# Row loads issued during the projection, and four score banks in the first steps of three attention layers

**Trace summary.** The page is one execution under the profiler, slowest core; times in us unless marked ns, Lnnn a source line. Parts: engine busy times, 40 slices in busy tenths (PEclk is TensorE's granted clock), DMA queues, the critical chain, the costliest instruction groups (busy, mean ns, idle before and its releaser), DMA issues.

```text
span 1014.9 us, 25468 instructions
## 1 busy us (share of the span) xinstructions
PE 786.9 (78%) x8620; PEld 566.7 (56%) x8620; DVE 653.7 (64%) x1786; ACT 528.4 (52%) x1139; POOL 423.2 (42%) x648
## 2 busy tenths in 40 slices
PE   4988989887428999987996428888866738888897
PEld 1566666674316777765774316656544426565565
DVE  3688888968436777746208547778768836675520
ACT  3434444426424666674546516667745826665453
POOL 6656666657531222224437601111134833334442
PEclk8889898987957999998998857999985969999799
DMA  6711111002486566511212774666100686671124
GB/s 156 212 37 47 47 46 46 2 1 68 111 209 106 108 115 119 92 26 55 71 42 70 205 138 83 105 112 108 35 2 0 195 227 143 155 168 56 46 70 117
DMA packets 61082, 95.06 MB, mean 94 GB/s; under 512 B 10270, under 2 KB 44590, under 8 KB 56366
## 3 DMA queue, kind: packets, MB, share of 16 engines
q1 hardware_dynamic: 60974, 93.63, 40.5%
HBM read 71.48 MB, written 21.12 MB: 91 GB/s over the span
## 4 chain that ended last, share of the span: by engine, by line
PE 32%; issue 17%; DMA 15%; DVE 12%; POOL 12%; SPq 7%; ACT 4%; DVEq 1%; POOLq 0%; ACTq 0%
DMA TKf<-parts_k_l 12%; DVE M L1296 5%; PE P L1776 5%; PE P L1768 4%; PE P L1617 4%; PE P L1696 4%; PE P L1642 2%; PE P L1595 2%; DVE XH L1257 2%; SPq L525 2%; POOL KBLK L652 2%; SPq L463 2%; DVE STATS L1245 2%; POOL TKf L640 2%; POOL Q3f L662 1%
## 5 line engine op out<-in xcount | busy, mean ns | idle before, releaser
L1296 DVE TENSOR_REDUCE M<-P 128x4 f32<-128x512 f32 x320 | 208.8, 686 | 116.8 <-PE P L1617 113.8
L963 ACT ACTIVATE PROB<-P 128x512 f32<-128x512 f32 x320 | 182.0, 593 | 65.4 <-PE P L1642 62.3
L751 POOL COPY HID<-VALL 128x144 f32<-128x144 f32 (+3 forms) x96 | 30.2, 317 | 339.8 <-PE P L1696 339.6
L1617 PE MATMUL P<-TKf,TQf 49*128 49x128 bf16 (+2 forms) x1280 | 82.6, 234 | 58.9 <-DMA TKf<-parts_k_l 35.5
L1617 PEld LDWEIGHTS P<-TKf,TQf 49*128 49x128 bf16 (+2 forms) x1280 | 57.0, 103 | 83.9 <-DVE M L1296 32.3
L909 ACT ACTIVATE XM<-P,V 128x128 f32<-128x128 f32 x192 | 76.4, 455 | 42.4 <-PE P L1551 42.3
L1696 PE MATMUL P<-PROB,HID 128*32 128x128 f32 x2560 | 93.7, 284 | 0.0
L1642 PE MATMUL P<-TQf,TKf 51*128 51x128 bf16 (+2 forms) x1280 | 78.9, 225 | 11.3 <-DMA TQf<-MT 8.8
L1776 PEld LDWEIGHTS P<-W,HID 128*128 128x128 f32 x512 | 65.7, 193 | 29.3 <-issue 17.8
L1551 PE MATMUL P<-ident,XH 128*128 128x128 f32 x192 | 37.6, 329 | 51.9 <-DVE XH L1257 51.9
L1028 ACT ACTIVATE HID<-P,C 128x512 f32<-128x512 f32 x64 | 44.0, 688 | 60.4 <-PE P L1768 60.4
(11 more groups left out here) (199 smaller groups left out, 1808.1 us busy)
## 6 DMA issues: line engine op xcount, KB each, us to landing
PROB<-gate_rows SPq DMA_DIRECT2D x32, 256.0 KB, 4.3
parts_q_l<-Q3f SPq DMA_DIRECT2D x32, 192.0 KB, 3.1
parts_k_l<-K3f SPq DMA_DIRECT2D x32, 192.0 KB, 3.3
TQf<-parts_q_l SPq DMA_DIRECT2D x32, 192.0 KB
TKf<-parts_k_l SPq DMA_DIRECT2D x32, 192.0 KB
XM<-gate_rows SPq DMA_DIRECT2D x24, 256.0 KB, 5.4
TQf<-parts_q_l SPq DMA_DIRECT2D x40, 128.0 KB
TKf<-parts_k_l SPq DMA_DIRECT2D x40, 128.0 KB
```

What stands on the lines that cost most here:

```text
L963: act.activation(PROB[:, r, l.first[j]:l.first[j] + 4, :].rearrange("p h q -> p (h q)"), bank(2 + j % 2), ACT.Exp).then_inc(ex, 1)
L1296: dve.tensor_reduce(M[:, r, l.first[j]:l.first[j] + 4], bank(j % 2).rearrange("p (h k) -> p h k", h=4), AX.X, ALU.max, negate=True).then_i ...
L1617: last = pe.matmul(bank(j % 2, 128 * i, 128 * i + 128), TQ[lo:lo + l.extra, r, h % 8, tok], TK[lo:lo + l.extra, r, h % 8, tok], start=not ...
```

**Old kernel.**

- time, median of 3 runs: 1025.02 us (1022.16 to 1025.96)
- the profiled execution's own time: 1016.64 us
- its span: 1014.9 us
- TensorE matmul busy, share of span: 78%
- VectorE, ScalarE, GpSimd busy: 64%, 52%, 42%
- chain of waits, share of DMA into TK from parts_k: 12% of the span
- chain of waits, 225 to 345 us: SyncE's issues of constant rows, L479 and L483: 3.6% and 6.6%
- granted clock of TensorE, 231 to 292, 292 to 332, 332 to 467 us: 0.78, 0.66, 1.00
- DMA share and rate, 231 to 292 us (first projection): 0.49, 131 GB/s
- DMA share and rate, 535 to 587 us (second projection): 0.57, 150 GB/s
- DMA share and rate, 778 to 820 us (third projection): 0.56, 176 GB/s

**Reference program.**

```python
xn = _layernorm(x, g1, be1)
xm = xn * (1.0 + sc_a[:, None, :]) + sh_a[:, None, :]
# _attention(xm, ...)
qkv = (x @ Wqkv).reshape(b, t, 3, H, hd).transpose(2, 0, 3, 1, 4)
q, k, v = (qkv[0], qkv[1], qkv[2])
scores = jnp.einsum('bhqd,bhkd->bhqk', q, k) * scale
scores = jnp.where(causal, scores, -jnp.inf)
attn = jax.nn.softmax(scores, axis=-1)
out = jnp.einsum('bhqk,bhkd->bhqd', attn, v)
```

**Change tried.** Queries and keys of groups 0 and 1 are loaded within the loop that writes the parts: after the writes of group g have been issued, SyncE issues the quarters of group loads that EARLY lists for g, and waits before the first quarter of a group until that group's writes have landed. Group 2 is loaded in steps 0 to 3 of the attention. The constant rows are set ahead of the loop, with one transfer for all three slots where there were three. The bias rows of groups 0 and 1 are loaded in steps 1 and 3. In steps 0 to 2 of each attention the first scores use banks 2 and 3 as well as 0 and 1; step 3 waits for their maxima before the second scores use banks 2 and 3.

```diff
+        EARLY = [(), (0,), (1, 2), (3, 4), (5,), (6,), (7,), ()]
+        def in_ramp(st):
+            return st.fixed is not None and st.fixed < S_S2
+        def qk_bank(l, st, j):
+            spare = in_ramp(st) and (j // 2 if l.banks == 4 else st.fixed % 2)
+            return j % 2 + (2 if spare else 0)
...
-                half = NG // 2
-                for s in range(half + G_MAIN):
-                    write_parts(Step(NG, s))
-                sp.wait_ge(wrq[0], WR_BASE[l.n] + 16 * l.halves * half // 2)
-                sp.wait_ge(wrk[0], WR_BASE[l.n] + 16 * l.halves * half // 2)
                 if l.n == 0:
                     sp.wait_ge(x0, B)
                 else:
                     sp.wait_ge(s2, S2_BASE[l.n])
                 for e in range(e_n):
                     lo = l.half * e + l.extra
-                    for r in range(3):
-                        sp.dma_start(TK[lo:lo + 2, r, :, :],
-                                     ones_b[:, :].unsqueeze(1).to_broadcast([2, 8, GT])).then_inc(ones_k, 16)
-                        if l.causal:
-                            for i, tile in enumerate((TQ, TK)):
-                                sp.dma_start(tile[lo - 1:lo, r, :, :],
-                                             step_rows[:, i, :].unsqueeze(1).to_broadcast([1, 8, GT]))\
-                                    .then_inc(ones_k, 16)
-                for s in range(half, NG):
-                    load_rows(0, 0, s - half)
-                    write_parts(Step(NG, s + G_MAIN))
-                for r in range(2):
-                    sp.wait_ge(wrq[r], WR_END[l.n])
-                    sp.wait_ge(wrk[r], WR_END[l.n])
+                    sp.dma_start(TK[lo:lo + 2, :, :, :].rearrange("p r g t -> p (r g) t"),
+                                 ones_b[:, :].unsqueeze(1).to_broadcast([2, 24, GT])).then_inc(ones_k, 16)
+                    if l.causal:
+                        for i, tile in enumerate((TQ, TK)):
+                            sp.dma_start(tile[lo - 1:lo, :, :, :].rearrange("p r g t -> p (r g) t"),
+                                         step_rows[:, i, :].unsqueeze(1).to_broadcast([1, 24, GT])).then_inc(ones_k, 16)
+                def written(g):
+                    for wr in (wrq, wrk):
+                        sp.wait_ge(wr[g % 2], WR_BASE[l.n] + 16 * l.halves * (g // 2 + 1))
+                for g in range(NG):
+                    write_parts(Step(NG, g + G_MAIN))
+                    for n in EARLY[g]:
+                        if n % GB == 0:
+                            written(n // GB)
+                        load_rows(n // GB, n // GB, n % GB)
...
-                load_rows(1, 1, 0)
...
-                load_biases(0, 0)
-                load_biases(1, 1)
...
-                    if st.fixed is None or st.fixed + 1 < B - GB:
-                        if st.mod(-1, GB) == 0 and st.past(2 * GB - 1):
+                    if st.fixed is not None and st.fixed < GB:
+                        if st.fixed == 0:
+                            written(2)
+                        load_rows(2, 2, st.fixed)
+                    if st.fixed in (1, 3):
+                        load_biases(st.fixed // 2, st.fixed // 2)
+                    if st.fixed == 4:
+                        for r in range(2):
+                            sp.wait_ge(wrq[r], WR_END[l.n])
+                            sp.wait_ge(wrk[r], WR_END[l.n])
+                    if st.fixed is None or 2 * GB <= st.fixed + 1 < B - GB:
+                        if st.mod(-1, GB) == 0:
                             sp.wait_ge(s2, S2_BASE[l.n] + l.banks * GB * (st.div(-1, GB) - 1))
                         load_rows(st.div(-1, GB) + 1, st.mod(-1 - GB, 12) // GB, st.mod(-1, GB))
...
                         dve.tensor_reduce(M[:, r, l.first[j]:l.first[j] + 4],
-                                          bank(j % 2).rearrange("p (h k) -> p h k", h=4),
+                                          bank(qk_bank(l, st, j)).rearrange("p (h k) -> p h k", h=4),
                                           AX.X, ALU.max, negate=True).then_inc(mx, 1)
...
-                pe.wait_ge(ones_k, 16 * (18, 24, 27)[l.n])
+                pe.wait_ge(ones_k, 16 * (6, 8, 9)[l.n])
...
-                        if l.n or st.past(1) or pair[0] >= 2:
+                        if in_ramp(st):
+                            if n >= 4:
+                                pe.wait_ge(mx, S2_BASE[l.n] + n - 4 + l.halves)
+                        else:
                             pe.wait_ge(mx, S2_BASE[l.n] + n - 2 + l.halves)
...
-                            mask_halves(0, future)
+                            mask_halves(qk_bank(l, st, pair[0]), future)
...
-                                last = pe.matmul(bank(j % 2, 128 * i, 128 * i + 128),
+                                last = pe.matmul(bank(qk_bank(l, st, j), 128 * i, 128 * i + 128),
...
+                        if st.fixed == S_S2 and p == 0:
+                            pe.wait_ge(mx, S2_BASE[l.n] + l.banks * S_S2)
```

More of the change, by code:

```diff
@@ L1295, in max_bank @@
                             dve.wait_ge(ms2, B * l.n + b - 1)
-                        dve.tensor_reduce(M[:, r, l.first[j]:l.first[j] + 4], bank(j % 2).rearrange("p (h k) -> p h k", h=4),
+                        dve.tensor_reduce(M[:, r, l.first[j]:l.first[j] + 4],
+                                          bank(qk_bank(l, st, j)).rearrange("p (h k) -> p h k", h=4),
                                           AX.X, ALU.max, negate=True).then_inc(mx, 1)
```

**Outcome.** Run time went down by 4.2%.

| | before | changed |
|---|---|---|
| first comparison: median | 1024.03 us (1022.16 to 1025.96, 4 runs) | 982.47 us (977.03 to 993.35, 4 runs) |
| ratio, 95% interval | | 0.9576 (0.9523 to 0.9629) |
| second comparison: median | 1019.81 us (1013.12 to 1030.59, 13 runs) | 985.86 us (984.29 to 988.98, 4 runs) |
| ratio, 95% interval | | 0.9679 (0.9637 to 0.9721) |

The kernel is faster by 34 to 42 us.

What follows compares the result with a forecast made beforehand. The prediction took TensorE's waits for row loads, at each projection's end and its attention's first steps, as what the change acts on. Starts 30, pairs 8 and late rows 8 us sum to 46, less 4 for contention: 983 us, range 969 to 1001.

Steps and rivals of the forecast that it cites:

- The starts: End of each projection: waits for row loads shrink, so first scores come 15, 9 and 6 us earlier, 30 us together.
- can land 1 or 2 us later: Projections: writes share SyncE and the queue with twice the loads; 4 us taken off the sum for contention.
- The pairs: First attention steps: with four banks VectorE's 1.29 us sets the pace; up to 6, about 4, 1 or 2; counted 8 us.
- a discount for the cold clock: After the first attention steps: some of the pairs' gain comes back as cold TensorE steps, so 8 us are counted.
- Rows of group 1 and of the maxima: Attentions: late rows, 3.50 us in the second and 5.57 us in the third, mostly go; about 8 us over three.
- The other side: Projections: early loads delay writes, 45 us more against 42 saved; 1028 us, or 1031 without pairs' gain; slower by over 0.5%: 0.03.

**Why the prediction was right in its sum and wrong in some of its terms.**

The prediction was 983 us, within 969 to 1001 us, faster with a chance of 0.94. Measured were 982.47 and, in a second comparison, 985.86 us, beside 1024.03 and 1019.81 us for the kernel before. The forecast gain was 42 us; the two comparisons gave 41.6 and 34.0 us, and the stages of two profiles 34.3 us. So the sum is right to within 8 us, and its agreement with the first comparison to half a us is luck.

**The main cause.** The change to the transfers brought the gain, in two parts of like size. With only the change to the constant rows (six large transfers ahead of all writes, in place of eighteen small ones amid them in the first layer, and likewise in the others) the kernel took 1005.6 us, at a ratio of 0.985, and its first projection 47.0 us instead of 57.0 us. With only the early row loads (group 2's loads and the bias rows moved with them) it took 1005.4 us, at 0.979 of its own comparison's 1024.9 us, and its second attention 154.6 us instead of 161.4. With both it took 988.8 us, at 0.9685; the whole change was at 0.9679 in the same comparison. With only the four score banks it was at 0.9976 (0.9942 to 1.0010). Whether the constant rows' part comes of moving them or of merging them, no run shows.

**The starts.** The prediction read TensorE's idle times of 21.89, 14.18 and 7.53 us before the first scores, and ScalarE's 12.29 us behind the eighteen constant transfers, and expected the first scores 15, 9 and 6 us earlier. They came 13.0, 5.7 and 2.0 us earlier. The mechanism was right: the waits for row loads are gone. But the prediction put both causes into one term, and the runs show they are separate. In the kernel with the early loads alone, TensorE still waited 17.58 us before its first score, for a projection held up by constant rows; with the constant rows alone it waited 10.14 us, for a row load.

**The step that was mis-sized: what the new transfers cost the projections.** The prediction said that a write "can land 1 or 2 us later" among twice the loads, and took off 4 us. With the loads of group 1 moved out of the projections, and group 0's spaced further apart, these lasted 41.2, 37.2 and 35.8 us instead of 44.0, 41.6 and 38.0: 9.4 us were lost there to row loads. That is what the starts fell short by (20.7 against 30 us), and without these loads the starts came 15.8, 10.1 and 4.2 us earlier than in the kernel before, 30.1 us together. The cost shows at two places. Single writes took longer to land (6.84 us on the changed kernel's chain of waits, 4.33 us with group 1 last), and SyncE, with two quarters of loads to issue between the writes of two groups, came round every 5.1 us in the first projection, in place of the 4.65 us that the prediction went by. No run tells the two apart. The DMA share of 0.57, averaged over a stage, had looked like room enough and says nothing of SyncE's own time. One more term was put at nothing: the six constant transfers ahead of all writes take 7.4 us of SyncE, and the first write of the first projection is issued 12.2 us after its first transpose in place of 8.7 us.

**The pairs.** The prediction gave 6, 4 and 1 or 2 us to the four banks, 8 us after a discount for the cold clock. Up to step 3 the gain is there: step 3 begins 9.8 us after the first score, against 14.5 us with two banks. Then the second scores of step 3 wait 3.04 us for the maxima's rows, and begin only 1.4 us earlier than with two banks; in the other attentions 0 and 0.4 us. About 2 us in all, not 8, by these timelines; the times (988.8 us without the four banks, 985.9 with them) can't tell it from nothing. The step that failed is that a faster first pass would reach the rest of the kernel; the next wait, for a transfer that was just in time before, took most of it. The prediction's own reason for a discount was cold TensorE steps afterwards. No run shows it at work: TensorE's granted clock was 0.50 for about 25 us from the first score of the first attention with the four banks, and for 26 us without them, and what took the gain is a wait for a transfer.

**Rows of group 1 and of the maxima.** The prediction gave them 8 us. With all changes to the transfers and the banks as before, the three attentions were 1.5, 7.4 and -0.1 us shorter than in the kernel before, 8.8 us together, so the size holds. The waits at the start of group 1 (1.68, 3.50 and 2.09 us) are gone, and the third attention's wait for the maxima's rows is 2.91 us in place of 5.57. The rest of the second attention's 7.4 us no run explains. That the rows of group 1 come in time is not enough, though. With group 1 loaded in one piece after the last writes TensorE had no wait for them either, but the maxima's rows, 4 KB, came 13.09 us after their issue and TensorE waited 13.93, 14.04 and 11.61 us for them: 1009.3 us in place of 985.9. The early loads also keep the queue clear for the first transfer that the attention can't do without.

**The other side.** The strongest rival, writes held up until the projections are bound by transfers (1028 us or more), was real in kind, at 9.4 us in place of 45. Its second figure doesn't add up: with the pairs' 8 us given back too it is 1036 us, not 1031.

**What to carry to other kernels.**

When the trace names a transfer as what ended a wait, ask what stood before its issue: here about half of the gain came with the constant rows, whose eighteen small issues in the first projection had held up the writes of the groups behind them. A bulk load on the same queue as a small, urgent transfer has to be judged by what stands ahead of the urgent one when it is issued, not by when the load's own data are needed. And a faster first pass is worth only what the next just-in-time transfer lets through.

**What the runs showed of the hardware.**

Merging transfers didn't make the issues shorter in proportion. The timeline of the changed kernel, SyncE at the six merged transfers and the first write behind them:

```profile
243.79 0.85 SPq L483 DMA_DIRECT2D TKf<-ones_b  x1
...
244.69 0.88 SPq L487 DMA_DIRECT2D TQf<-step_rows  x1
...
245.62 1.79 SPq L487 DMA_DIRECT2D TKf<-step_rows  x1
...
247.45 0.72 SPq L483 DMA_DIRECT2D TKf<-ones_b  x1
...
248.21 0.76 SPq L487 DMA_DIRECT2D TQf<-step_rows  x1
...
249.02 2.18 SPq L487 DMA_DIRECT2D TKf<-step_rows  x1
...
251.24 1.38 SPq L459 DMA_DIRECT2D parts_q_l<-Q3f  x2
```

Six take 7.4 us of SyncE (251.20 less 243.79), eighteen took 12.8 us. The two longest issues, 1.79 and 2.18 us, each came right behind two others, and are as long at the same two places in the kernel with the constant rows alone (1.80 and 2.18 us). A wait for room in the queue would look like this, but no run tested it.

TensorE's clock stayed at its lower level long into an attention, and for different times in executions of the same kernel. The windows behind the third attention's first score, in the changed kernel's second profile and then in its first (columns: window in us; its length and the busy time of TensorE's matmuls, weight loads, VectorE, ScalarE and GpSimd, each with its count; granted clock; DMA share; GB/s):

```profile
796.00:811.00 15.00, 8.77 (x76) 6.26 (x76) 8.25 (x20) 3.68 (x9) 3.68 (x5) 0.50 1.02 245
811.00:824.00 13.00, 11.97 (x162) 8.67 (x158) 9.16 (x27) 8.45 (x21) 4.40 (x13) 0.92 0.36 86
```

```profile
797.00:810.00 13.00, 6.92 (x53) 4.98 (x54) 7.20 (x17) 2.65 (x7) 3.76 (x5) 0.50 1.00 226
810.00:827.00 17.00, 16.70 (x149) 11.62 (x149) 8.32 (x23) 8.07 (x21) 3.69 (x10) 0.50 0.36 79
827.00:840.00 13.00, 12.14 (x140) 8.82 (x137) 7.84 (x23) 6.83 (x17) 3.39 (x9) 0.73 0.47 109
```

A granted clock of 0.50 is the lower level, 1.2 GHz. In the execution of the first profile it held through 17 us in which TensorE was busy for 16.70 us. The third attention lasted 118.6 us there and 112.2 us in the other. Beside such differences, and the 4 us between the graph layers of two profiles, 2 us of the banks are small. What decides when the clock rises is left open.
